# An edge pass in which ScalarE and TensorE take the steps of a turn in another order

## What was changed

ScalarE norms the first unit and makes its Gelus ahead of the loop. In a turn it sends the unit before, makes this unit's score exponents, then norms the next unit's rows and makes that unit's Gelus, and then makes the gates' exponent of this unit. TensorE begins a turn with this unit's results of experts 0 and 1, transposes the next unit's rows, makes the results of experts 2 and 3, and then the next unit's hidden products. The semaphore `hid_free` is gone. In the last turn the next unit is a repetition (its number wraps around), so one unit's hidden layer is made that nothing reads.

```diff
--- before.py
+++ after.py
@@ -1218,8 +1218,8 @@
         picked, win_in, win_late, win_clear, win_seen, win_free = (sem(f"w_{n}") for n in (
             "picked", "in", "late", "clear", "seen", "free"))
         step_s, scored, exped, gap_s, gap_exped = (sem(f"w_{n}") for n in ("step", "scored", "exped", "gap", "gap_exped"))
-        normed, turned, featT_s, hid_mm, hid_s, hid_free, res_mm, res_free, summed, out_done = (sem(f"x1_{n}") for n in (
-            "normed", "turned", "featT", "hid_mm", "hid", "hid_free", "res_mm", "res_free", "summed", "out_done"))
+        normed, turned, featT_s, hid_mm, hid_s, res_mm, res_free, summed, out_done = (sem(f"x1_{n}") for n in (
+            "normed", "turned", "featT", "hid_mm", "hid", "res_mm", "res_free", "summed", "out_done"))
         block = ctx.enter_context(nc.Block())
 
         edges_v = edges_dram.rearrange("(s q c) w -> s q (c w)", c=PART_TILES, q=P)
@@ -1468,7 +1468,6 @@
                 step(dve.tensor_tensor(one[:, :, :], one[:, :, :], per4(first[:, :]), ALU.mult))
 
                 take(dve, res_mm, 1)
-                dve.sem_inc(hid_free, 1)
 
                 settle()
                 for e in range(E):
@@ -1587,38 +1586,40 @@
                 take(act, summed, 1)
                 act.dma_start(out[:, bass.ds(unit * UNIT, UNIT), :], y[:, :, :]).then_inc(out_done, 16)
 
-            def turn(mine, before):
+            def hidden(unit):
                 for v in range(UNIT):
-                    b = mine * UNIT + v
+                    b = unit * UNIT + v
                     last = act.activation(feat[:, v, :], x[:, bass.ds(b, 1), :].rearrange("p o f -> p (o f)"), ACT.Identity,
                                           bias=shift[:, bass.ds(b, 1)], scale=rstd[:, bass.ds(b, 1)])
                 last.then_inc(normed, 1)
                 take(act, turned, 1)
                 act.activation(featT[:, :], b_featT[:, :, :].rearrange("p v i -> p (v i)"), ACT.Copy).then_inc(featT_s, 1)
-                take(act, hid_free, 1)
                 for c in range(E * HC1):
                     act.wait_ge(hid_mm, c + 1)
                     act.activation(hid[:, c, :], b_hid[:, c % 2, :], ACT.Gelu, bias=b1[:, c:c + 1]).then_inc(hid_s, 1)
                 act.sem_inc(hid_mm, -E * HC1)
+
+            def turn(before, after):
                 send(before)
                 take(act, scored, 1)
                 act.activation(sc[:, :, :, :], sc[:, :, :, :], ACT.Exp).then_inc(exped, 1)
                 act.activation(fade[:, :, :], fade[:, :, :], ACT.Exp).then_inc(exped, 1)
+                hidden(after)
                 take(act, gap_s, 1)
                 act.activation(w_taken[:, :, :], w_taken[:, :, :], ACT.Exp, scale=1.0 / HEADS).then_inc(gap_exped, 1)
 
             act.wait_ge(planned, 1)
             more, rest, late = bounds(act)
+            hidden(planned_unit(act, 1))
             with act.Fori(0, more) as t:
-                turn(planned_unit(act, t + 1), planned_unit(act, t))
+                turn(planned_unit(act, t), planned_unit(act, t + 2))
             with act.Fori(0, late) as m:
-                turn((m + UNITS - rest) & (UNITS - 1), (m + 2 * UNITS - 1 - rest) & (UNITS - 1))
+                turn((m + 2 * UNITS - 1 - rest) & (UNITS - 1), (m + UNITS + 1 - rest) & (UNITS - 1))
             send(UNITS - 1)
             act.wait_ge(out_done, 16)
 
         @block.tensor
         def _(pe):
-            pe.sem_inc(hid_free, 1)
             pe.sem_inc(res_free, 1)
             pe.wait_ge(drawn, 4)
 
@@ -1635,26 +1636,39 @@
             last.then_inc(turned_plan, 1)
             pe.wait_ge(weights_in, 64)
 
-            def turn():
+            def turn_rows():
                 take(pe, normed, 1)
                 for v in range(UNIT):
                     last = pe.transpose(b_featT[:, v, :], feat[:, v, :], ident)
                 last.then_inc(turned, 1)
-                take(pe, featT_s, 1)
-                for c in range(E * HC1):
+
+            def hidden(chunks):
+                for c in chunks:
                     if c >= 2:
                         pe.wait_ge(hid_s, c - 1)
                     pe.matmul(b_hid[:, c % 2, :], w1[:, c // HC1, c % HC1 * P:(c % HC1 + 1) * P], featT[:, :], start=True, stop=True).then_inc(hid_mm, 1)
-                take(pe, res_free, 1)
-                take(pe, hid_s, E * HC1)
-                for e in range(E):
+
+            def results(experts):
+                for e in experts:
                     pe.matmul(b_res[:, e, :, :], ones[0:1, :], b2[0:1, e, :].unsqueeze(1).to_broadcast([1, UNIT, FEAT]), start=True, stop=False)
                     for v in range(UNIT):
                         for c in range(HC1):
                             last = pe.matmul(b_res[:, e, v, :], hid[:, e * HC1 + c, v * P:(v + 1) * P], w2[:, e * HC1 + c, :], start=False,
                                              stop=(v == UNIT - 1 and c == HC1 - 1))
-                last.then_inc(res_mm, 1)
-
+                return last
+
+            def turn():
+                take(pe, res_free, 1)
+                take(pe, hid_s, E * HC1)
+                results((0, 1))
+                turn_rows()
+                results((2, 3)).then_inc(res_mm, 1)
+                take(pe, featT_s, 1)
+                hidden(range(E * HC1))
+
+            turn_rows()
+            take(pe, featT_s, 1)
+            hidden(range(E * HC1))
             pe.wait_ge(planned, 1)
             more, rest, late = bounds(pe)
             with pe.Fori(0, more):
```

## The computation

```python
h = (x_flat @ W_gat).reshape(M, HEADS, NUM_EXPERTS)
...
e = jax.nn.leaky_relu(a_src[src] + a_dst[dst], negative_slope=0.2)
e_max = jax.ops.segment_max(e, dst, num_segments=M)
ee = jnp.exp(e - e_max[dst])
denom = jax.ops.segment_sum(ee, dst, num_segments=M)
alpha = ee / (denom[dst] + 1e-16)
msg = h[src] * alpha[:, :, None]
agg = jax.ops.segment_sum(msg, dst, num_segments=M).reshape(M, HEADS * NUM_EXPERTS) + b_gat
scores = _layernorm(agg, ln_gamma, ln_beta).reshape(M, HEADS, NUM_EXPERTS).mean(1)
topk_s, topk_i = jax.lax.top_k(scores, TOP_K)
w = jax.nn.softmax(topk_s, axis=-1)
for ei in range(NUM_EXPERTS):          # 4 experts, TOP_K = 2
    g = jnp.where(topk_i == ei, w, 0.0).sum(-1)
    hh = jax.nn.gelu(x @ W1[ei] + b1[ei], approximate=False)
    out = out + g[..., None] * (hh @ W2[ei] + b2[ei])
```

## The kernel as it stood

| what | value |
|---|---|
| median of three runs | 3108.3 us |
| profiled execution, its own time | 3110.91 us |
| span of its trace | 3108.5 us |
| mean granted TensorE clock | 0.792 |
| busy: VectorE, GpSimd, TensorE, ScalarE | 2254.2, 1848.4, 1783.1, 1204.9 us |
| 2000 to 2500 us: GpSimd, VectorE, TensorE, ScalarE busy | 380.48, 300.47, 268.87, 128.94 us |
| 2000 to 2500 us: granted clock | 0.76 |
| norms of one unit, four activations (L1593), last unit | 1.77 us |
| transposes of one unit (L1641), last unit | 1.08 us |
| one Gelu (L1601) | 0.69 us |

### Profiler output for the unedited kernel

How to read it: one execution, slowest core, us unless ns; L and a number is a source line. 1 busy time by engine, 2 the same in 40 slices (tenths; PEclk the granted TensorE clock), 3 DMA queues, 4 the chain that set the end, 5 groups by cost and what they waited for, 6 DMA issues and landing times. The chain is left out here.

```text
span 3108.5 us, 31205 instructions
## 1 busy us (share of the span) xinstructions
PE 1783.1 (57%) x8789; PEld 1236.2 (40%) x8829; DVE 2254.2 (73%) x4422; ACT 1204.9 (39%) x2447; POOL 1848.4 (59%) x1723
## 2 busy tenths in 40 slices
PE   0776763308788887365873245654455544555445
PEld 0555653306565555255771123332233222333223
DVE  7998978698999999887744365555655556555666
ACT  2576674414444444165861122222222222222222
POOL 5600024773545555365676777777777777777772
PEclk9899885559999999597975677777777777777777
DMA  5697000110111110222112111221122211222121
GB/s 213 212 357 286 4 18 22 44 31 28 38 42 40 48 44 11 81 68 67 29 37 41 38 34 42 44 42 35 39 42 44 42 36 39 42 44 42 31 43 36
DMA packets 170130, 192.35 MB, mean 62 GB/s; under 512 B 59241, under 2 KB 126096, under 8 KB 169008
## 3 DMA queue, kind: packets, MB, share of 16 engines
q1 hardware_dynamic: 107616, 118.69, 11.5%
q0 software_dynamic: 57088, 62.48, 9.8%
q10 hardware_dynamic: 5328, 9.97, 0.9%
HBM read 91.70 MB, written 105.25 MB: 63 GB/s over the span
## 5 line engine op out<-in xcount | busy, mean ns | idle before, releaser
L1519 POOL DMA_INDIRECT edge_rows<-node_table,edge_ids x1024 | 995.6, 972 | 313.0 <-issue 293.6
L1146 POOL DMA_INDIRECT token_results<-arena,token_of x160 | 253.2, 1583 | 294.7 <-ACT arena L1082 215.0
L583 DVE TENSOR_TENSOR sort_ping<-sort_pong 128x1024 f32<-128x1024 f32 (+1 forms) x232 | 395.1, 1744 | 11.3 <-ACT sort_pong L1016 6.6
L1139 POOL DMA_INDIRECT slots<-arena,send x128 | 175.9, 1374 | 376.7 <-ACT arena L1038 341.3
L583 DVE TENSOR_TENSOR sort_pong<-sort_ping 128x1024 f32<-128x1024 f32 (+1 forms) x230 | 389.9, 1736 | 8.7 <-ACT sort_ping L1016 3.7
L1641 PE MATMUL x_b_featT<-ident,x_feat 128*128 128x128 f32 x128 | 34.8, 427 | 620.2 <-PEq L1243 620.2
L1391 DVE TENSOR_TENSOR win_score<-win,masked 128x320 f32<-128x320 f32 x64 | 28.7, 490 | 444.2 <-DMA win<-edge_table,win_ids 443.0
L1158 POOL DMA_INDIRECT arena<-keys,row_ids x256 | 251.1, 981 | 150.2 <-issue 75.3
L1647 PE MATMUL x_b_hid<-x_featT,x_w 128*128 128x512 f32 x512 | 310.1, 760 | 28.3 <-PEq L1243 28.3
L1654 PEld LDWEIGHTS x_b_res<-x_w,x_hid 128*128 128x128 f32 x2048 | 245.0, 196 | 97.2 <-issue 97.2
L1641 PEld LDWEIGHTS x_b_featT<-ident,x_feat 128*128 128x128 f32 x128 | 22.9, 217 | 625.6 <-issue 625.6
(11 more groups left out here) (346 smaller groups left out, 4098.3 us busy)
## 6 DMA issues: line engine op xcount, KB each, us to landing
edge_table<-zeros SPq DMA_DIRECT2D x8, 5120.0 KB, 35.7
edge_rows<-node_table,edge_ids POOLq DMA_INDIRECT x1024
arena<-slots SPq DMA_DIRECT2D x40, 260.0 KB, 2.6
slots<-zeros SPq DMA_DIRECT2D x2, 5120.0 KB, 24.4
edge_table<-edge_rows SPq DMA_DIRECT2D x64, 160.0 KB, 1.9
out_dram<-x_y ACTq DMA_DIRECT2D x33, 256.0 KB, 4.2
x<-in_x_dram SPq DMA_DIRECT2D x4, 2048.0 KB, 18.3
adjacent<-in_adj_dram SPq DMA_DIRECT2D x32, 256.0 KB, 2.7
```

Of the source, the lines that this page charges most:

```text
L583: step(dve.tensor_tensor(vb[:, :, t, :], va[:, :, 0, :], va[:, :, 1, :], op))
L1139: pool.indirect_dma_start(slots_dram, bass.IndirectOffsetOnAxis(send[:, q:q + 1], 0), sent_feat[:, n % 2, v, :], None, bounds_check=EXPERT ...
L1146: pool.indirect_dma_start(rows_dram, bass.IndirectOffsetOnAxis(token_of[:, n % 4, r:r + 1], 0), res[:, n % 2, r, :], None, bounds_check=TO ...
L1519: pool.indirect_dma_start(rows[:, u, c, :], None, table_dram, bass.IndirectOffsetOnAxis(ids[:, u, c:c + 1], 0)).then_inc(rows_in[u], 16)
```

## Timing with the edit

About level: a run takes 0.43% more time than it did.

The changed kernel takes 3119.2 us (median of 9 runs, 3113.6 to 3127.8) against 3106.1 us before (10 runs, the three from before the change among them). The ratio is 1.0043, 95% interval 1.0031 to 1.0055: about 13 us slower. One execution of it was profiled first (span 3127.1 us, high in its range), and a second one in the experiments (3110.8 us).

What follows compares the result with a forecast made beforehand. The prediction took GpSimd's gathers to bound the edge pass, hiding the longer VectorE chain except in the last two units. There 5.4 - 1.3 + 4.5 - 2.3 = 6.3 us gave 3114.6 us, range 3109 to 3120.

Steps and rivals of the forecast that it cites:

- The end: Last two units, back to back: the gates' exponent waits behind the Gelus; 5.4 - 1.3 + 4.5 - 2.3 = 6.3 us slower.
- a table load of 1.28 us: ScalarE: the load leaves the score exponents for the gates' exponent, saving 1.3 us in the first of the last two units.
- TensorE to be hardly idle in the last turn: Last unit: TensorE's products go faster, so the longer way to the gates costs an estimated 4.5 us instead of 5.4.
- a forecast of 20.4: Last unit, VectorE from messages to gates: 15.9 us before, lengthened by an estimated 4.5 us.
- The other terms: Messages to gates 21.3 us in the first of the last two units; 2.3 us saved in the last, exponents no longer queueing.
- The gathering turns: Edge pass: 34 gathers on GpSimd set each turn's pace, about 42 us; VectorE's chain may grow up to 13 us unfelt.
- the store's earlier landing: Edge pass: earlier stores of the output could let the window land a microsecond sooner; not in the sum.

Runs made afterwards that it cites:

- The zeroing: Changed kernel with the gates' exponent ahead of the Gelus, plus VectorE setting 640 elements per partition of the message buffer to zero before the scores: 3122.8 us, ratio 1.0052.

## Afterwards

### Why the prediction was right in direction and range, and wrong in its sum

The forecast was 3114.6 us (+6.3 us), all of it in the two units that end the kernel, with a range of 3109 to 3120; the time is 3119.2 us, +13 us. The loss has two causes of about equal size, and the forecast had one. That the time still fell inside the range is in part luck: half of it comes from a part that the forecast put at nothing.

**The end, forecast +6.3 us: right mechanism, too small a price.** It said that the gates' exponent would wait behind the next unit's Gelus, hidden by the gathers in all turns but the last two. Measured on two traces each, the time from the start of the scores of turn 31 (the last turn paced by gathers) to the end grew from 65.2 and 65.3 us to 75.5 and 71.5 us, mean +8.3. That the waiting is the cause is shown in the trace: with the gates' exponent put back ahead of the Gelus VectorE goes from messages to gates in 15.9 us in both units, as before, and the end takes 67.5 us. The timed runs can't show it by themselves: 3118.1 us against 3119.6 for the changed kernel beside it, with intervals of some 4 us either way.

The price was too low in two terms. First, the forecast moved a table load of 1.28 us from the score exponents to the gates' exponent; the trace has it at both (a third load a turn, 96 in the edge pass where there were 64), so the saving in turn 31 did not come. In the last turn alone the scores' load is missing. The Trainium skill, "ScalarE activation tables: per-element evaluation and per-set limits", section "Table sets in the compiler and the runtime", says that the loads are placed block by block. The trace agrees in the first loop: its 31 turns load ahead of the score exponents, though each turn before ended in an exponent. It does not in the last turn, which is a loop of its own and begins without a load. The two loops differ in how they are entered, the first behind the Gelus made ahead of it, the second behind an exponent; that the load stands there because of this one entry fits all traces, but no run tests it. That term is 1.3 us.

Second, the forecast took TensorE to be hardly idle in the last turn and its products to go faster. TensorE stood still 8.5 us ahead of that turn's results and then ran at the 1.2 GHz level, an expert in 5.6 to 5.7 us instead of 3.03. Where that hit the last expert, the last unit's way from messages to gates was 22.9 us, and where it hit only the first two, 19.6 us, against a forecast of 20.4: 0.9 us too little in the mean. The other terms came out: 21.6 and 20.9 us from messages to gates in turn 31 against 21.3, and 2.4 us saved ahead of the last messages against 2.3.

**The gathering turns, forecast 0: the step that failed.** The forecast said that gathers set the pace and that VectorE's chain may therefore grow by 13 us a turn unfelt. The longer chain was indeed unfelt, but the step took the gathers' own length as fixed. They took 995.6 and 993.8 us in sum before and 1006.0 and 1000.3 us after (two traces each), for the same 1024 instructions, and the 30 turns between the first and the last paced window took 8.8 us more (1306.1 against 1297.3 us, means of two). A turn took 43.3 us before, not the 42 that the forecast read; this enters nothing else. The main cause of this half is the place of the output store. Before, ScalarE issued it up to 2.5 us behind the window's second gather; now it goes ahead of that gather in 37 of 58 turns, the window lands 0.2 to 0.4 us sooner in the mean, and VectorE's scores and messages fall on other instants of the running gathers, which then take longer: in one turn 1.18, 1.19 and 1.29 us for three gathers that took 1.03, 0.94 and 1.09 in the same turn before. With the store moved ahead and nothing else changed in the kernel before, the 30 turns took 1305.0 us and the kernel 3114.4 us, against 3105.9 us beside it (ratio 1.0029). In the kernel with the gates' exponent put back, three operations of 0.2 us that nothing needs, put in front of the scores, brought the 30 turns from 1307.5 to 1296.2 us and the kernel from 10.4 to 1.0 us above the kernel before (3118.1 and 3107.1 us, in two sessions). The forecast had named the store's earlier landing, as a possible gain of a microsecond; the landing did come sooner, and it was the loss.

**Rejected:** that TensorE's new order slows the gathers (the store alone does it with the old order, and with the new order and later scores the 30 turns took 1296.2 us, as before), and that the store's presence spares them (with it away but the scores later, they are fast).

Left open is what on the chip holds a gather up. The Trainium skill, "SBUF — State Buffer", section "Who interferes with whom", says that VectorE in its two-port modes contends with GpSimd for a shared port pair, which one of them holds for a whole instruction while the other blocks, that a VectorE instruction with two inputs in SBUF contends with a GpSimd instruction that reads SBUF, and that `tensor_reduce` never contends. The traces agree in kind. Of the 533 gathers (all nine traces, the 30 turns) that ran beside nothing but the message multiplications, with two inputs in SBUF, half took over 1.0 us, up to 2.23. The 609 that ran beside nothing but the 4.4 us reduction of the messages took 0.945 us in the mean and at most 0.96, like the 2292 beside no VectorE instruction at all. The zeroing, which reads nothing, is another matter: a gather that began beside its 0.59 us took 1.69 us, and by the page it could contend only in a two-port mode, which no run here shows or excludes. How much a gather loses depends on where VectorE's instruction starts within it; what in the gather is held up stays open.

### What to carry to other kernels

An engine that sets the pace has a pace that others can change: compare the mean time of its instructions, not only its waits, and sort the turns by the instant at which a neighbour starts. A step moved "off the critical path" still has to be priced in the first and last turns, where nothing hides it, with the clock TensorE has after a wait there and with the table loads that stand at the head of a loop. A store or a load that is moved takes its neighbours' landing times with it.

### What the runs showed that was not expected

- A gather of 0.94 us on GpSimd takes mostly 1.0 to 1.3 us where VectorE's scores or messages hold it up, up to 1.6 in some turns and 2.23 in seven, and 1.69 us beside a zeroing of 640 elements. By the start of the scores a turn loses 0.67 to 1.53 us, with a drop of 0.8 us from one 0.2 us step of lag to the next.
- 0.6 us more work a turn on VectorE took a kernel from 10.4 to 1.0 us above the kernel before.
- Behind the first window of the changed kernel's first trace, 94 of 126 experts' results took over 4.5 us each, most of them 5.7 to 5.8, where 3 of 124 did before; the granted clock of these turns was 0.69 against 0.75. TensorE's busy time rose by 193 us, 181 of it in the 30 gathering turns, whose slack hides it.
